# Low parts of expert weights 9 and 11 formed by TensorE and ScalarE instead of VectorE, and the mask of tile 2 made earlier

## The chip, the cores and the metric

The kernel runs on one core of a Trainium2 chip. The metric is the device time of one execution in microseconds (us), the median of three runs. The profiled execution is a single one; its span is counted from its first recorded instruction to the last, and what lies around the span makes up the rest of its time.

## The reference

`x` has 1354 rows of 256. The first half is a graph attention layer over a 0/1 matrix `adj` (1354 x 1354), the second a feed-forward layer with a shared part and 8 experts.

```python
def gnn(inp, adj, W, a, wtrans):            # inp = layernorm(x)
    h = inp @ W
    e = leaky_relu(h @ a[:F] + (h @ a[F:]).T, 0.2)
    att = softmax(where(adj > 0, e, NEG_INF), axis=1)
    neg = -softmax(where(adj > 0, -e, NEG_INF), axis=1)
    return elu(concatenate([att @ inp, neg @ inp], axis=1) @ wtrans)
x = x + gnn(...)
flat = layernorm(x) * ln_scale + ln_bias
out_shared = swiglu(flat @ shared_in_w.T) @ shared_out_w.T + shared_out_b
# 2 groups of 4 experts: the best group, in it the best 2 experts, weights comb
h_expert = swiglu(flat @ expert_in_w.T)
routed = cnt @ expert_out_bias
for e in range(8):
    routed = routed + comb[:, e:e + 1] * (h_expert @ expert_out_weight[e].T)
return x + out_shared + routed
```

## The kernel before

The rows are worked through in 11 tiles of 124 rows (the last has 114). Each engine has its own list of instructions, written out by hand and run in that order; semaphores tie the lists together. One tile goes through these stages:

- ScalarE makes the mask of the tile (`mask`, lines 599 and 601) from a slab of `adj`; VectorE reduces over it twice (`prepare_max`, line 915) and forms the row shifts in `mcol` (`prepare_shift`, to line 929); TensorE transposes these into a PSUM bank (`mrow_part`, line 1276) and ScalarE copies them out (`mrow_copy`, line 671). ScalarE also makes 11 `ramps` (line 656).
- TensorE multiplies mask and shifts into the two score banks, banks 0 and 1 of PSUM (`shifts`, line 1285; `q_ps`); VectorE adds the ramps (`scores`, line 942), ScalarE takes the exponentials and their float16 high parts, GpSimd the low parts (`lows`, line 539), and TensorE multiplies them with the values (`attend`, lines 1297 to 1302).
- The tail of the tile, on VectorE: `tail_start` (lines 950 to 960, with the minimum for the elu in line 956), then the exponential of the elu on ScalarE (`elu_part`, line 675), then `tail_middle` (line 965 on) and `tail_end` (line 977), which gives `y`. In it GpSimd makes the reciprocal of the deviation (`rstd`, line 518).
- TensorE transposes `y` (`flat_transposes`, line 1310); then come the logits (line 1316), the hidden layers (`hidden`, line 1338), the transposed counts (`counts`, line 1344), their copy (`cnt_copy`, ScalarE, line 703), the shared output (`shared_out`, lines 1355 to 1360) and four pairs of experts (`expert_pair`, lines 1374 to 1378).

In the general loop, `tile(t)`, the attention of tile t and the feed-forward part of tile t-1 are interleaved.

Every product with weights is made in float16 from a high and a low part, so each of the 14 weight blocks of 128 x 1024 (`weights[0]` to `weights[13]`) has to be split once: hi = float16(256 w), lo = float16(256 w - hi). The float32 block comes by DMA into one of six `stage` buffers. Blocks 6 to 9 are the first four slices of the output weights of experts 0 to 3, blocks 10 to 13 those of experts 4 to 7. Before the change blocks 2, 3 and 5 are split by GpSimd; 10 and 12 by ScalarE (high part and scaled copy, lines 613 and 615, `weight_scaled`) with the low part on GpSimd (line 534); all the others by ScalarE (high, line 606, `weight_hi`) and VectorE (low, line 832, `weight_lo`).

The last of this splitting falls into `first_tile`, a stretch written for the feed-forward part of tile 0 together with the end of the attention of tile 1 and the preparation of tile 2. Three lists matter there.

- ScalarE: ... `weight_hi(9)`, `hid_high(0, 0)`, `tanhs(0, 1)`, `cnt_copy(0)`, `weight_hi(11)`, `hid_high(0, 1)`, `weight_hi(13)`, `mask(2)`, `weight_scaled(12)`, `ramps(2)`, `mrow_copy(2)`, `elu_part(1)`. (`hid_high`, line 695, makes the high part of the hidden activations.)
- VectorE: ... `swiglu(0, 1)` (lines 1030 and 1034), `weight_lo` of 9, 11 and 13, then `prepare` of tile 2, `add_shared(0)` (line 1040), `tail_start(1)`, `add_pair(0, 0)` (lines 1058 and 1061), `tail_middle(1)`, `add_pair(0, 1)`, `tail_end(1)`.
- TensorE: ... `hidden(0, 1)`, `attend(1, 2)`, `counts(0)`, `shared_out(0)`, `first_high` of pairs 0 and 1 (line 1388), `first_h_low` of both (line 1396), `first_weight_low` of both (line 1404), `mrow_part(2)`, the same three for pair 2, and then `tile(2)` with `shifts(2, 0)` and `flat_transposes(1)`.

`first_weight_low` waits for the low parts of its four blocks, `first_h_low` for GpSimd's low part of the hidden activations (`hid_low`, line 548). GpSimd's list there is `weight_low(10)`, `hid_low(0, 1)`, a wait for `mcol` of tile 2, `weight_low(12)`, `rstd(1)`.

Of the kernel before, what the change touches and what calls it, by code (L numbers as in the profile page):

```python
# [19 lines left out]
P = 128  # L20
F32 = mybir.dt.float32
F16 = mybir.dt.float16
# [24 lines left out]
def gnn_moe_kernel(nc, x, adj, gat_w, gat_a, wtrans, ln_pair, sh_in, sh_out, sh_out_b,  # L47
# [18 lines left out]
    STAGES = 6  # L66
# [14 lines left out]
    with ExitStack() as ctx:  # L81
        def sb(name, shape, dt=F32):
            return ctx.enter_context(nc.sbuf_tensor(name, shape, dt))

        def sem(name):
            return ctx.enter_context(nc.semaphore(name))
# [19 lines left out]
        bias_parts = sb("bias_parts", [P, C], F16)  # L106
        ident_b = sb("ident_b", [P, P], BF16)
        ident_h = sb("ident_h", [P, P], F16)
        ident_f = sb("ident_f", [P, P])
        t_parts = sb("t_parts", [P, T, 3], BF16)  # L110
        t_rows = sb("t_rows", [3, NP], BF16)
# [86 lines left out]
        V_BANK = [0, 5, 4, 6, 7, 5, 4, 6, 7, 5, 4]  # L198
        v_ps = [psum[:, n, :] for n in V_BANK]
        mrow_ps = f_ps[1].bitcast(F16)  # L200
        first_mrow_ps = acc_ps[1].bitcast(F16)
        fill_ps = f_ps[1]
        t_rows_ps = psum[:, 2:4, :].rearrange("p b n -> p (b n)").bitcast(BF16)
# [7 lines left out]
        small_in = sem("small_in")  # L211
        staged = [sem(f"staged{n}") for n in range(STAGES)]
        x_pad = sem("x_pad")
        zeros = sem("zeros")
        fill_ready = sem("fill_ready")
        consts = sem("consts")
# [140 lines left out]
        weights = weight_list()  # L357
        BY_POOL = [2, 3, 5, 10, 12]
        BY_ACT_POOL = [10, 12]
        BY_ACT_DVE = [n for n in range(len(weights)) if n not in BY_POOL]  # L360

        def low_done(eng, n):

            if n in BY_POOL:
                eng.wait_ge(w_lo_pool, BY_POOL.index(n) + 1)
            else:
                eng.wait_ge(w_lo, BY_ACT_DVE.index(n) + 1)

        def high_done(eng, n):

# [11 lines left out]
        def flat_free(ap):  # L382

            return ap if len(ap.shape) == 2 else ap.rearrange("p a b -> p (a b)")
# [78 lines left out]
        def _(pool):  # L463
# [7 lines left out]

            nc.gpsimd.memset(ident_b[:, :], 0.0)
            nc.gpsimd.memset(ident_h[:, :], 0.0)
            nc.gpsimd.memset(neg_half[:, :], -0.5)
            link(nc.gpsimd.memset(ident_f[:, :], 0.0))
            for m in (ident_f, ident_b, ident_h):
                nc.gpsimd.affine_select(out=m[:, :], in_=m[:, :], compare_op=ALU.not_equal, fill=1.0, base=0,
                                        pattern=[[-1, P]], channel_multiplier=1)
            nc.gpsimd.memset(minus_big[:, :], -BIG)
            pool.wait_ge(zeros, 1)  # L480
            for s in range(2):
# [109 lines left out]
        def _(act):  # L591
# [11 lines left out]
            def weight_hi(n):  # L603
                src, hi, _ = weights[n]
                act.wait_ge(staged[n % STAGES], 16 * (n // STAGES + 1))
                nc.scalar.activation(flat_free(hi), stage[:, n % STAGES, :], ACT.Copy, scale=W_SCALE).then_inc(w_hi, 1)

            def weight_scaled(n):
# [5 lines left out]
                act.wait_ge(w_hi_pool, k + 1)  # L614
                nc.scalar.activation(st, st, ACT.Copy, scale=W_SCALE).then_inc(w_scaled, 1)

            def normalise(t):

                act.wait_ge(normed0, t + 1)
                nc.scalar.activation(inp[:, t, :], xall[:, t, :], ACT.Identity, bias=norm0[:, 1, t:t + 1],  # L620
                                     scale=norm0[:, 0, t:t + 1]).then_inc(inp_ready, 1)
# [79 lines left out]
            def cnt_copy(t):  # L701
                act.wait_ge(cnt_tr, t + 1)
                nc.scalar.activation(cnt_t[:, :], cnt_ps[:, 0:P], ACT.Copy).then_inc(cnt_copied, 1)
# [9 lines left out]
            def first_tile():  # L713
                flat_part(0)
                exps(1, 2)
                highs(1, 2)
                weight_hi(7)
                weight_hi(8)
                route_exp(0)
                weight_scaled(10)  # L720
                tanhs(0, 0)
                weight_hi(9)
                hid_high(0, 0)
                tanhs(0, 1)
                cnt_copy(0)
                weight_hi(11)
                hid_high(0, 1)
                weight_hi(13)
                mask(2)
                weight_scaled(12)  # L730
                ramps(2)
                mrow_copy(2)
                elu_part(1)
# [87 lines left out]
        def _(dve):  # L821
# [242 lines left out]
            def first_tile():  # L1064
                gate(0)
                weight_lo(7)
                weight_lo(8)
                swiglu(0, 0)
                gate_end(0)
                swiglu(0, 1)  # L1070
                weight_lo(9)
                weight_lo(11)
                weight_lo(13)
                prepare_start(2)
                prepare_max(2, 0)
                prepare_max(2, 1)
                prepare_shift(2)
                add_shared(0)
                tail_start(1)
                add_pair(0, 0)  # L1080
                tail_middle(1)
                add_pair(0, 1)
                tail_end(1)
                add_pair(0, 2)
# [107 lines left out]
        def _(pe):  # L1192
# [205 lines left out]
            def first_weight_low(p, first_weight):  # L1398
# [5 lines left out]
                    ins = mm(bank, lhsT=h_hi[:, 1, k, :], rhs=ew[:, 1, k, cols], start=False, stop=(k == KH - 1))  # L1404
                ins.then_inc(pair_mm, 1)

            def first_tile():
                attend(1, 0)
                shifts(1, 2)
                flat_transposes(0)  # L1410
                attend(1, 1)
                gate_logits(0, logit_ps)
                pe.wait_ge(rows_done, 3)
                low_done(pe, 1)
                low_done(pe, 2)
                hidden(0, 0)
                low_done(pe, 3)
                low_done(pe, 4)
                hidden(0, 1)
                attend(1, 2)  # L1420
                counts(0)
                low_done(pe, 5)
                pe.wait_ge(bias_done, 2)
                shared_out(0)
                first_high(0, 6)
                pe.wait_ge(cnt_copied, 1)
                first_high(1, 6)
                first_h_low(0)
                first_h_low(1)
                first_weight_low(0, 6)  # L1430
                first_weight_low(1, 6)
                mrow_part(2)
                pe.wait_ge(so_used, 1)
                first_high(2, 10)
                first_h_low(2)
                first_weight_low(2, 10)

            def tile(t, more):
                f = t - 1
                shifts(t, 0)  # L1440
                flat_transposes(f)
                pe.wait_ge(mrow_ready, t + 1)
                expert_pair(f - 1, 3)
                shifts(t, 1)
                gate_logits(f, logit_ps)
                hidden(f, 0)
                attend(t, 0)
                shifts(t, 2)
                hidden(f, 1)
                counts(f)  # L1450
                attend(t, 1)
                shared_out(f)
                attend(t, 2)
                expert_pair(f, 0)
                if more:
                    mrow_part(t + 1)
                expert_pair(f, 1)
                expert_pair(f, END_ORDER[0][2] if t_is_end(t) else 2)
# [99 lines left out]
```

## Time and profile before

| | |
|---|---|
| median of 3 runs | 350.06 us (349.93 to 350.45) |
| profiled execution: its time | 350.08 us |
| profiled execution: its span | 348.3 us |
| TensorE busy | 329.4 us (95% of the span) |
| VectorE busy | 283.1 us (81%) |
| ScalarE busy | 209.5 us (60%) |
| GpSimd busy | 145.6 us (42%) |

PE is TensorE's matrix unit, PEld its loading of weights (which runs beside it), DVE VectorE, ACT ScalarE, POOL GpSimd. A busy share is an average over stages; which engine ends last in a stage is read from the order of time.

### The profile page before, as it was taken

The page shows a single profiled execution, that of the slowest core. Times are in us where ns is not written, and L with a number is a line of the kernel's source. Part 1 is how long each engine was busy: PE and PEld are TensorE (multiplying, and loading weights), DVE is VectorE, ACT ScalarE, POOL GpSimd, SP SyncE. Part 2 cuts the span into 40 slices and gives each one's busy share as a digit, 9 for nine tenths or more (in the row PEclk, how much of TensorE's full clock was granted, in tenths as well). Part 3 has the DMA queues.
Part 4 walks back from the last instruction along what each step waited for, and adds up shares of the span by engine and source line. Part 5 has one row for each costly group of instructions (what it writes and reads, how often), then busy time and mean ns, then how long its engine had stood idle before and what let it go on. Part 6 is the DMA issues. An engine that isn't in the chain of part 4 may idle for free.

```text
span 348.3 us, 7648 instructions
## 1 busy us (share of the span) xinstructions
PE 329.4 (95%) x2935; PEld 232.0 (67%) x2936; DVE 283.1 (81%) x731; ACT 209.5 (60%) x394; POOL 145.6 (42%) x143
## 2 busy tenths in 40 slices
PE   7999967976699999999999999999999999999996
PEld 3554545842496696696696696696696696696663
DVE  7786988999889689689689689689689689685474
ACT  3879987878495395395395395395395395361130
POOL 7657623662254264264264264264264264261120
PEclk9989999999999999999999999999999999999999
DMA  7992952222030030030030030030030000000000
GB/s 242 298 261 66 240 146 64 62 60 77 3 94 0 2 95 1 2 94 0 2 94 1 2 94 1 1 94 2 0 87 3 0 16 2 0 18 3 12 5 13
DMA packets 10392, 19.64 MB, mean 56 GB/s; under 512 B 2100, under 2 KB 7460, under 8 KB 10356
## 3 DMA queue, kind: packets, MB, share of 16 engines
q1 hardware_dynamic: 10356, 19.15, 20.0%
q8 instruction: 23, 0.38, 0.5%
q14 instruction: 13, 0.11, 0.1%
HBM read 17.75 MB, written 1.39 MB: 55 GB/s over the span
## 4 chain that ended last, share of the span: by engine, by line
PE 79%; DVE 10%; ACT 5%; issue 3%; POOL 2%; DVEq 0%; POOLq 0%
PE psum L1338 15%; PE psum L1374 10%; PE psum L1375 10%; PE psum L1378 10%; PE psum L1302 7%; PE psum L1297 6%; PE psum L1298 6%; PE psum L1285 3%; DVE ew L832 2%; PE psum L1231 2%; PE psum L1355 1%; PE psum L1359 1%; PE psum L1356 1%; POOL work L539 1%; PE psum L1316 1%
## 5 line engine op out<-in xcount | busy, mean ns | idle before, releaser
L539 POOL TENSOR_TENSOR work<-work 128x992 f16<-128x992 f32 (+3 forms) x33 | 70.8, 2144 | 43.3 <-ACT work L666 42.8
L1375 PE MATMUL psum<-ew,h_hi 128*128 128x512 f16 x164 | 62.1, 379 | 0.0
L1374 PE MATMUL psum<-ew,h_hi 128*128 128x512 f16 x164 | 62.1, 379 | 0.0
L1338 PE MATMUL psum<-flat_hi,in_hi 128*128 128x124 f16 (+1 forms) x352 | 57.9, 217 | 0.3 <-POOL flat_lo L543 0.3
L1338 PE MATMUL psum<-flat_hi,in_lo 128*128 128x124 f16 (+1 forms) x352 | 57.9, 217 | 0.0
L1338 PE MATMUL psum<-flat_lo,in_hi 128*128 128x124 f16 (+1 forms) x352 | 57.9, 217 | 0.0
L1297 PE MATMUL psum<-v_hi,work 128*128 128x257 f16 x242 | 54.8, 273 | 0.2 <-ACT work L666 0.2
L1298 PE MATMUL psum<-v_lo,work 128*128 128x256 f16 x242 | 54.8, 273 | 0.0
L548 POOL TENSOR_TENSOR h_lo<-hid,h_hi 128x496 f16<-128x496 f32 (+1 forms) x22 | 30.7, 1396 | 37.0 <-ACT h_hi L695 37.0
L1058 DVE SCALAR_TENSOR_TENSOR acc_o<-psum,comb,acc_o 128x256 f32<-128x256 f32 x43 | 20.8, 484 | 28.8 <-PE psum L1378 28.1
L1378 PE MATMUL psum<-ew,h_lo 128*128 128x512 f16 x164 | 42.1, 379 | 0.0
L942 DVE TENSOR_TENSOR work<-psum,ramp 128x496 f32<-128x496 f32 (+3 forms) x66 | 38.1, 619 | 4.0 <-PE psum L1285 3.8
L661 ACT ACTIVATE work<-work 128x992 f32<-128x992 f32 (+3 forms) x33 | 31.4, 950 | 16.1 <-DVE work L942 16.1
L682 ACT ACTIVATE flat<-psum,lnsb 128x128 f32<-128x128 f32 x22 | 8.9, 453 | 50.9 <-PE psum L1310 50.9
L656 ACT ACTIVATE ramp<-s_row,t_ramp 128x124 f32<-128x124 f32 (+1 forms) x121 | 36.3, 383 | 0.0
L915 DVE CUSTOM_DVE_ANT_0 ttr_out<-madj,t_row 128x1354 bf16<-128x1354 bf16 x22 | 35.9, 1633 | 0.0
L1338 PEld LDWEIGHTS psum<-flat_hi,in_hi 128*128 128x128 f16 x352 | 35.2, 100 | 0.6 <-issue 0.4
L1338 PEld LDWEIGHTS psum<-flat_lo,in_hi 128*128 128x128 f16 x352 | 34.4, 98 | 0.2
L1338 PEld LDWEIGHTS psum<-flat_hi,in_lo 128*128 128x128 f16 x352 | 34.4, 98 | 0.0
L1302 PE MATMUL psum<-v_hi,work 128*128 128x257 f16 x242 | 32.1, 272 | 0.2 <-POOL work L539 0.2
L666 ACT ACTIVATE work<-work 128x992 f16<-128x992 f32 (+3 forms) x33 | 31.6, 956 | 1.0
L1378 PEld LDWEIGHTS psum<-ew,h_lo 128*128 128x128 f16 x164 | 16.0, 98 | 19.3
(196 smaller groups left out, 667.5 us busy)
## 6 DMA issues: line engine op xcount, KB each, us to landing
adj_sb<-adj SPq DMA_DIRECT2D x11, 592.4 KB
stage<-ex_out SPq DMA_DIRECT2D x8, 512.0 KB, 4.8
out<-acc_o SPq DMA_DIRECT2D x11, 112.0 KB
xall<-x SPq DMA_DIRECT2D x1, 1120.0 KB
xall<-x SPq DMA_DIRECT2D x2, 512.0 KB, 4.9
stage<-sh_in SPq DMA_DIRECT2D x2, 512.0 KB, 10.1
stage<-ex_in SPq DMA_DIRECT2D x2, 512.0 KB, 11.6
adj_sb<-adj SPq DMA_DIRECT2D x10, 63.5 KB
```

The source lines that it names most:

```text
L539: nc.gpsimd.tensor_tensor(scored(p_lo[:, u], t, u), scored(prob[:, u % 2], t, u), scored(p_hi[:, u], t, u), ALU.subtract).then_inc(plo_don ...
L656: nc.scalar.activation(ramp[:, j, 0:r], s_row[:, i], ACT.Relu, bias=t_ramp[:, j:j + 1], scale=1.0 - SLOPE).then_inc(ramp_ready, 1)
L666: nc.scalar.activation(scored(p_hi[:, u], t, u), scored(prob[:, u % 2], t, u), ACT.Copy).then_inc(phi_done, 1)
L915: prep.link(nc.vector.tensor_tensor_reduce(out=ttr_out[:, :], in0=madj[t % 2][:, 0:N], in1=t_row[:, 0:N], scale=1.0, scalar=-2 * BIG, op0= ...
L942: nc.vector.tensor_tensor(o3, q3, ramp[:, j0:j0 + n, 0:rows(t)], ALU.subtract if s else ALU.add).then_inc(z_done, 1)
L1297: mm(acc_ps[s][:, 0:VW], lhsT=p_hi[:, u, s, i], rhs=v_hi[:, j0 + j, s, 0:VW], start=(j0 + j == 0), stop=False)
L1298: mm(acc_ps[s][:, 0:C], lhsT=p_hi[:, u, s, i], rhs=v_lo[:, j0 + j, s, :], start=False, stop=False)
L1302: ins = mm(acc_ps[s][:, 0:VW], lhsT=p_lo[:, u, s, j * P:(j + 1) * P], rhs=v_hi[:, j0 + j, s, 0:VW], start=False, stop=(j0 + j == T - 1))
L1338: ins = mm(bank[:, c * P:c * P + rows(t)], lhsT=a[:, w, k, cols], rhs=b[:, k, 0:rows(t)], start=(n == 0), stop=(n == len(terms) - 1))
L1374: mm(bank, lhsT=h_hi[:, 1, k, :], rhs=ew[:, 0, k, cols], start=(k == 0), stop=False)
L1375: mm(bank, lhsT=h_hi[:, 1, k, :], rhs=ew[:, 1, k, cols], start=False, stop=False)
L1378: ins = mm(bank, lhsT=h_lo[:, 1, k, :], rhs=ew[:, 0, k, cols], start=False, stop=(k == KH - 1))
```

## The change

VectorE no longer forms the low parts of blocks 9 and 11. TensorE multiplies the staged float32 block with a float32 identity into the two score banks (1024 columns, two products of 512), adds the product of the float16 high part with a diagonal of -1/256 (two products of 512 again), and ScalarE multiplies what stands in the banks by 256 and writes it out as float16. The diagonal is made by GpSimd at the start. ScalarE's list is reordered: `mask(2)` stands ahead of `hid_high(0, 1)`, `weight_hi(11)` behind it, and the two `weight_rest` copies stand ahead of and behind `weight_hi(13)`.

```diff
+        minus_ident = sb("minus_ident", [P, P], F16)
+        rest_ps = psum[:, 0:2, :].rearrange("p b n -> p (b n)")
...
+        BY_PE = [9, 11]
         BY_ACT_DVE = [n for n in range(len(weights)) if n not in BY_POOL]
+        BY_DVE = [n for n in BY_ACT_DVE if n not in BY_PE]
...
+            elif n in BY_PE:
+                eng.wait_ge(w_lo_act, BY_PE.index(n) + 1)
             else:
-                eng.wait_ge(w_lo, BY_ACT_DVE.index(n) + 1)
+                eng.wait_ge(w_lo, BY_DVE.index(n) + 1)
...
+            nc.gpsimd.memset(minus_ident[:, :], 0.0)
...
+            nc.gpsimd.affine_select(out=minus_ident[:, :], in_=minus_ident[:, :], compare_op=ALU.not_equal, fill=-1.0 / W_SCALE, base=0,
+                                    pattern=[[-1, P]], channel_multiplier=1)
...
+            def weight_rest(n):
+                _, _, lo = weights[n]
+                act.wait_ge(w_rest, BY_PE.index(n) + 1)
+                nc.scalar.activation(flat_free(lo), rest_ps, ACT.Copy, scale=W_SCALE).then_inc(w_lo_act, 1)
...
                 cnt_copy(0)
+                mask(2)
+                hid_high(0, 1)
                 weight_hi(11)
-                hid_high(0, 1)
+                weight_rest(9)
                 weight_hi(13)
-                mask(2)
+                weight_rest(11)
                 weight_scaled(12)
...
                 swiglu(0, 1)
-                weight_lo(9)
-                weight_lo(11)
                 weight_lo(13)
...
+            def weight_rest_whole(n):
+
+                pe.wait_ge(staged[n % STAGES], 16 * (n // STAGES + 1))
+                pe.wait_ge(z_done, 4 * NU)
+                after(pe, w_lo_act, BY_PE.index(n))
+                st = stage[:, n % STAGES, :]
+                for a in (0, 512):
+                    mm(rest_ps[:, a:a + 512], lhsT=ident_f[:, :], rhs=st[:, a:a + 512], start=True, stop=False)
+
+            def weight_rest_high(n):
+                _, hi, _ = weights[n]
+                high_done(pe, n)
+                for a in (0, 512):
+                    ins = mm(rest_ps[:, a:a + 512], lhsT=minus_ident[:, :], rhs=flat_free(hi)[:, a:a + 512], start=False, stop=True)
+                ins.then_inc(w_rest, 1)
...
                 attend(1, 2)
+                weight_rest_whole(9)
                 counts(0)
+                weight_rest_high(9)
...
                 first_h_low(0)
+                weight_rest_whole(11)
+                weight_rest_high(11)
                 first_h_low(1)
...
             def tile(t, more):
                 f = t - 1
+                if isinstance(t, int) and t == 2:
+                    pe.wait_ge(w_lo_act, len(BY_PE))
```

## Rows read from the trace of the kernel before

**Rows 1.** Windows: busy us (instructions) of each engine, granted clock, DMA share, GB/s
```profile
core 0: us, PE busy (x) PEld busy (x) DVE busy (x) ACT busy (x) POOL busy (x), PEclk, DMA share, GB/s
90.85:345.42 254.57, 254.57 (x2357) 186.89 (x2357) 204.51 (x553) 140.99 (x275) 98.11 (x66) 1.00 0.09 25
```

**Rows 2.** Timeline, TensorE: start us, us, engine, line, out<-in [idle before <-releaser]
```profile
71.48 0.82 PE L1302 MATMUL psum<-v_hi,work 128*128 128x257 f16 x6
72.49 0.22 PE L1344 MATMUL psum<-ident_h,cnt 128*128 128x128 f16 x1 [0.19 <-DVE cnt L1011]
...
76.22 1.90 PE L1388 MATMUL psum<-ew,h_hi 128*128 128x512 f16 x8 [0.86 <-ACT h_hi L695]
...
84.67 0.28 PE L1276 MATMUL psum<-ident_h,mcol 128*128 128x128 f16 x2 [2.62 <-DVE mcol L929]
...
90.85 0.44 PE L1310 MATMUL psum<-ident_f,tail_sb 128*128 128x128 f32 x2 [2.67 <-DVE tail_sb L977]
```

**Rows 3.** Timeline, VectorE, 75 to 112 us
```profile
75.43 5.15 DVE L832 SCALAR_TENSOR_TENSOR ew<-stage,ew 128x1024 f16<-128x1024 f32 x3
80.52 1.56 DVE L915 CUSTOM_DVE_ANT_0 ttr_out<-madj,t_row 128x1354 bf16<-128x1354 bf16 x1
...
86.15 0.82 DVE L956 TENSOR_SCALAR tail_sb<-tail_sb 128x256 f32<-128x256 f32 x1
...
88.26 0.41 DVE L965 SCALAR_TENSOR_TENSOR tail_sb<-tail_sb 128x256 f32<-128x256 f32 x1
...
90.40 0.40 DVE L977 TENSOR_SCALAR tail_sb<-tail_sb,mv 128x256 f32<-128x256 f32 x1
...
111.13 0.29 DVE L956 TENSOR_SCALAR tail_sb<-tail_sb 128x256 f32<-128x256 f32 x1
```

**Rows 4.** Timeline, ScalarE, 73 to 88 us
```profile
73.37 0.27 ACT L703 ACTIVATE cnt_t<-psum 128x128 f16<-128x128 f16 x1
73.53 1.06 ACT L606 ACTIVATE ew<-stage 128x1024 f16<-128x1024 f32 x1
75.55 0.62 ACT L695 ACTIVATE h_hi<-hid 128x496 f16<-128x496 f32 x1 [0.97 <-DVE hid L1034]
76.07 1.04 ACT L606 ACTIVATE ew<-stage 128x1024 f16<-128x1024 f32 x1
77.02 1.32 ACT L599 ACTIVATE madj<-adj_sb 124x1354 bf16<-124x1354 f32 x1
...
79.70 1.04 ACT L613 ACTIVATE ew<-stage 128x1024 f16<-128x1024 f32 x1
80.77 1.06 ACT L615 ACTIVATE stage<-stage 128x1024 f32<-128x1024 f32 x1
81.73 3.27 ACT L656 ACTIVATE ramp<-s_row,t_ramp 128x124 f32<-128x124 f32 x11
84.99 0.39 ACT L671 ACTIVATE mrow<-psum 128x256 f16<-128x256 f16 x1
87.00 0.42 ACT L675 ACTIVATE tail_sb<-tail_sb 128x256 f32<-128x256 f32 x1 [1.63 <-DVE tail_sb L956]
```

**Rows 5.** Timeline, GpSimd, 2 to 85 us
```profile
2.31 0.29 POOL L477 TENSOR_SCALAR_AFFINE_SELECT ident_h<-ident_h 128x128 f16<-128x128 f16 x1
...
5.07 0.23 POOL L506 TENSOR_SCALAR norm<-mv 128x2 f32<-128x2 f32 x1 [0.74 <-DVE mv L849]
...
74.16 2.13 POOL L534 TENSOR_TENSOR ew<-stage,ew 128x1024 f16<-128x1024 f32 x1
76.25 2.12 POOL L548 TENSOR_TENSOR h_lo<-hid,h_hi 128x496 f16<-128x496 f32 x1
84.69 2.13 POOL L534 TENSOR_TENSOR ew<-stage,ew 128x1024 f16<-128x1024 f32 x1 [6.33 <-DVE mcol L929]
```

**Rows 6.** Single lines over the whole run: duration ns min/median/max, first and last start
```profile
L1316 PEld LDWEIGHTS psum<-gates,flat x44: 188/192/192, 64.0 to 333.4; 128*128 128x128 f32 x44
L1316 PE MATMUL psum<-gates,flat x44: 175/258/258, 64.2 to 333.5; 128*128 128x10 f32 x44
L1239 PE MATMUL psum<-ga_sb,work x8: 167/251/251, 12.5 to 13.2; 128*128 128x2 f32 x8
L832 DVE SCALAR_TENSOR_TENSOR ew<-stage,ew x6: 1210/1584/2419, 61.9 to 79.4; 128x1024 f16<-128x1024 f32 x6
L711 ACT ACTIVATE s_row<-psum x1: 857/857/857, 60.8 to 60.8; 128x842 f32<-128x842 f32 x1
L644 ACT ACTIVATE t_row<-psum x1: 1281/1281/1281, 19.5 to 19.5; 128x1354 f32<-128x1354 f32 x1
L548 POOL TENSOR_TENSOR h_lo<-hid,h_hi x22: 1057/1132/2115, 73.1 to 336.0; 128x496 f16<-128x496 f32 x20, 128x456 f16<-128x456 f32 x2
```

More of the change, by code:

```diff
@@ L213, in gnn_moe_kernel @@
         x_pad = sem("x_pad")
+        w_rest = sem("w_rest")
+        w_lo_act = sem("w_lo_act")
         zeros = sem("zeros")
```

## The prediction

> **What bounds the kernel now.** I read the busy times by window first. From 90.85 us, where TensorE transposes `y` of tile 1, to 345.42 us it is busy for 254.57 of 254.57 us at full clock [rows 1]. Nothing in that stretch waits, so whatever moves the transpose at 90.85 moves the end by as much, and nothing after it can take anything back. The question is therefore only when `y` of tile 1 comes. TensorE waits 2.67 us for it, and 2.62 us a little earlier for `mcol` [rows 2].
>
> The timelines of the other engines say what is late. VectorE runs without a gap from its three low parts (75.43, 5.15 us together) through the two reductions over the mask (80.52), the tail (line 956 at 86.15, line 965 at 88.26) to `y` at 90.40 [rows 3]. ScalarE keeps up beside it: mask done about 79.8, `mrow_copy` at 84.99, and the elu exponential at 87.00, which ended at 87.42, 0.84 us before line 965 asked for it [rows 3, 4]. So VectorE's list bounds this stretch and ScalarE's is under one microsecond behind it.
>
> **Prices of the new pieces.** A float32 product leaves two records per call: line 1316 has 44 records for 11 x 2 calls, line 1239 has 8 for 4 [rows 6]. Such a record takes 251 ns with 2 columns and 258 ns with 10, so 0.875 ns a column, 2.1 cycles at 2.4 GHz; 512 columns are 0.43 us a record, 0.86 us a call, 1.72 us for the two calls of a block. Bounds: float16 products of 512 columns stand 0.215 us apart (8 in 1.90 us less the overhang of the last, [rows 2]), so if a call cost only two of these it would be 0.43 us a call, 0.86 us a block; if none of the four loads of 0.192 us [rows 6] were hidden, 1.72 + 0.77 = 2.5 us a block. I take 1.72, since the slope is measured on this very kind. The two float16 products of the high part are 0.43 us.
>
> The Trainium skill ("TensorE: Matmul & The Clock Gate", section on weight-path perf modes) says that fast weight load is off for float32. The 192 ns loads here agree with that. With them hidden under 0.43 us of streaming the sum stays; exposed, it is the rival further down.
>
> `weight_rest` on ScalarE reads 1024 columns of PSUM; the neighbours are 842 columns in 0.86 us and 1354 in 1.28 us [rows 6], which gives 1.01 us, and as one instruction follows another about 0.09 us before it has ended (76.07 + 1.04 against 77.02, [rows 4]), 0.93 us in the queue. GpSimd's memset and diagonal at the start cost at most 0.29 us each, 0.58 us together, against 0.74 us in which it waits for VectorE before 5.07 [rows 5]; I take nothing, and without that cover it would be 0.6. No DMA is added. The next `adj` slab may start a little earlier since `mask(2)` frees its buffer sooner, which nothing needs.
>
> **What it does to the order.** What is removed from VectorE is two of three low parts, at 5.15 less the undisturbed 1.21 of the third [rows 3, 6], 3.9 us. But block 13 stays on VectorE, ahead of the reductions over the mask, and its high part comes from ScalarE, where it now stands behind more work. I follow ScalarE's list step by step.
>
> 1. TensorE ends `attend(1, 2)` at 71.48 + 6 x 0.11 = 72.14 (six records in 0.82 us, the last 0.27 long, so 0.11 apart, [rows 2]). `weight_rest_whole(9)` stands there now (its block and the score banks are long ready), so `counts(0)` moves from 72.49 to 72.14 + 1.72 = 73.86, and ends at 74.08. Queued behind it on ScalarE is `cnt_copy`: 74.12 in place of 73.37.
> 2. `mask(2)` starts 0.16 later, at 74.28; it takes 77.02 to 79.70, 2.68 us [rows 4]. So `hid_high(0, 1)` starts at 76.96 and ends at 77.58; before it ended at 76.17. The wait for `hid` that it had (0.97 us) is used up by the mask.
> 3. `weight_hi(11)` 77.48, `weight_rest(9)` 78.43, `weight_hi(13)` 79.38 to 80.42. Before, the latter ended at 77.11.
> 4. VectorE, idle since 75.5, makes the low part of block 13 from 80.46 to 81.7. The first reduction starts at 81.65 in place of 80.52: 1.13 us later. That is the first result: freed of 3.9 us of work, VectorE reaches its reductions later than before, since it now waits for ScalarE.
> 5. TensorE: `first_high` of pairs 0 and 1 starts at 77.63, takes 8 x 0.215 = 1.72; `first_h_low(0)` 0.86 (GpSimd's low part is ready by 78.8); then `weight_rest_whole(11)` from 80.21 to 81.93 and the high part to 82.36, which ends at 82.53. Block 9's copy ended at 79.4, so its wait for the banks costs nothing.
> 6. ScalarE stands waiting from 80.4 for this: `weight_rest(11)` starts at 82.57, `weight_scaled(12)` at 83.50, the ramps (81.73 - 79.70 = 2.03 later) at 85.53, `mrow_copy` (3.26 later) at 88.79, `elu_part(1)` at 89.08 to 89.50. Behind `mrow_copy` waits `shifts(2, 0)` on TensorE, which is in front of the transpose, but it is 0.4 us long and done by 89.7.
> 7. VectorE's tail by its own list: reductions 1.13 us later, line 956 at 87.28. GpSimd's `weight_low(12)`, released by ScalarE at 85.6, runs to 87.8, and line 956 ends after it (see below), at 87.94 in place of 86.97: line 965 could start 0.97 us later than before, at 89.23. The elu comes at 89.54 and is later. So line 965 starts at 89.54 against 88.26, **1.28 us late**, and `y` and the transpose with it, at 92.1. The other two rows in between (`rstd` on GpSimd, `add_pair`) keep their distances.
>
> The profiled execution takes 350.08 us, of which the span is 348.3; 350.08 + 1.28 = 351.4. The median before, 350.06, is the same within 0.02, so 351.4 stands for the median too. Of what is lost, 0.75 us come from `counts` behind the float32 products and the rest from two copies on ScalarE and the wait in step 6.
>
> **Where VectorE and GpSimd meet.** The three low parts took 5.15 us, not 3 x 1.21 = 3.63, and GpSimd's `hid_low` beside them 2.12 us and not its usual 1.13 [rows 3, 5, 6]. Line 956 took 0.82 us at 86.15 and 0.29 at 111.13 [rows 3]; beside the first, GpSimd ran from 84.69 to 86.82 [rows 5]. The stretches are as long as if each engine had waited for the other's instruction to end, and I reckon both ways: with such a wait line 956 is held to GpSimd's end, without it line 965 could start 0.3 us sooner; either way the elu is later, so only the second rival hangs on it. The Trainium skill ("SBUF — State Buffer", section "Who interferes with whom") calls the shared port pair an exclusive lock for VectorE instructions with two SBUF inputs or in a two-port mode; by that rule the trace agrees, and the low part of block 13 with GpSimd idle beside it takes the bare 1.21 us.
>
> **Rivals.**
>
> Not slower: the float32 products are cheap (0.86 us a block). For: a float16 pair costs that, and the slope rests on 8 columns. Against: the slope itself. Then `counts` ends at 73.22, before ScalarE wants it, step 3 ends at 79.67, and the reductions start only 0.35 us later; `weight_rest(11)` starts at 80.87 and the elu ends at 87.8. GpSimd's `weight_low(12)` would run about 84.0 to 86.1 and be over when line 956 comes at 86.50, which then takes 0.29 in place of 0.82: 0.35 - 0.53 = -0.18, 349.9 us. It decides where a block costs less than about 1.0 us on TensorE. If the stretch of line 956 is not gone with GpSimd, it is +0.35, 350.4.
>
> Faster, as the change says: VectorE's list is 3.9 us shorter. For: it bounded the stretch without a gap. That needs `weight_hi(13)` done before 79.3 (80.52 less the 1.23 us from its end to the reductions in step 4), and with every wait at zero the list from 73.53 gives 2.68 + 0.52 + 0.95 + 0.93 + 1.04, which ends at 79.65. Only if that order did not hold, as if the copies cost ScalarE next to nothing, would ScalarE's whole list without waits let the elu end at 86.5, 1.7 us early: 348.4.
>
> Dearer: the loads of float32 weights are exposed (2.5 us a block). Step 1 and step 5 each get 0.77 longer, both on ScalarE's path: 1.28 + 1.54 = 2.8, 352.9. For: 192 ns each is long. Against: the four records of line 1239 and their loads overlap.
>
> **How the numbers follow.** My sum (1.28, with an error of half a microsecond from the overheads between engines) 0.68: 350.9 to 351.9. Dearer 0.13, cheap products 0.14, faster 0.05. This measurement can tell about 0.2%, 0.7 us, from no change. Slower by more: 0.66 of the first and all of the dearer, 0.79; the same: cheap products and the lower edge, 0.16; faster 0.05. The range for 8 in 10 takes in the cheap and most of the dearer: 350.0 to 353.0.
>
> **What would show it.** Right: in the changed profile each float32 record of 512 columns stands 0.43 us from the next; `cnt_t` is copied at about 74.1; VectorE is idle some 5 us before its one low part, which waits for ScalarE and starts at 80.5; ScalarE waits about 2 us for TensorE before its second copy from PSUM; the elu exponential starts about 89.1 straight after `mrow_copy`, line 965 waits for it, and TensorE transposes at 92.1 with no wait after. Wrong: float32 records 0.2 us apart, or line 965 released by VectorE's own list, or any wait of TensorE after the transpose.

## The result and the profile after

| | before | after |
|---|---|---|
| median, runs side by side | 350.00 us (6 runs, 348.25 to 351.79) | 352.20 us (6 runs, 351.34 to 353.73) |
| ratio to before, 95% interval | | 1.0078 (1.0043 to 1.0113) |
| profiled execution, its span | 350.08, 348.3 | 352.97, 351.3 |

The changed kernel is slower, by less than 1%. The time forecast was 351.4, in a range of 350.0 to 353.0; the executions overlap between the kernels, and the same changed kernel measured again (a_same, below) gave 1.0051 (1.0025 to 1.0078). A ratio is the recorded comparison of the executions and not the quotient of the two medians, which is 1.0063 here and lies within the interval.

Windows of the changed kernel, cut at TensorE's first transpose of `y` (tile 0, from here on A), at its second (tile 1, B; line 1326 now, 1310 before) and at the last product of the shared output; the last window lies inside the second. Columns as in [rows 1].

```profile
60.81:92.09 31.28, 25.82 (x212) 16.73 (x212) 24.60 (x57) 23.10 (x39) 12.30 (x8) 1.00 0.19 56
92.09:348.23 256.14, 256.13 (x2356) 187.33 (x2357) 204.37 (x553) 140.95 (x275) 98.01 (x66) 0.99 0.09 25
93.15:96.60 3.45, 3.45 (x10) 1.22 (x8) 0.96 (x2) 2.70 (x4) 0.95 (x2) 0.51 0.02 5
```

These two distances take the result apart. From A to B: 31.28 us, before 90.85 - 61.10 = 29.75, so 1.53 later. From B to the end: 256.14 against 254.46 before (90.85 to a last shared product at 345.31), 1.68 longer although TensorE is busy throughout in both [rows 1]: from about 93.1 to 96.6 it ran at 0.51 of full speed, its level of 1.2 GHz. A itself came 0.29 earlier, as it varies from run to run. 1.53 + 1.68 - 0.29 = 2.92, the difference of the spans (3.0) within rounding.

TensorE in the timeline of the changed kernel; these rows answer [rows 2].

```profile
71.19 0.82 PE L1318 MATMUL psum<-v_hi,work 128*128 128x257 f16 x6
71.85 1.88 PE L1430 MATMUL psum<-stage,ident_f 128*128 128x512 f32 x4
73.57 0.22 PE L1360 MATMUL psum<-ident_h,cnt 128*128 128x128 f16 x1
...
77.33 1.90 PE L1404 MATMUL psum<-ew,h_hi 128*128 128x512 f16 x8 [1.51 <-ACT h_hi L711]
...
79.94 1.88 PE L1430 MATMUL psum<-stage,ident_f 128*128 128x512 f32 x4
81.65 0.59 PE L1436 MATMUL psum<-ew,minus_ident 128*128 128x512 f16 x2
...
92.09 0.44 PE L1326 MATMUL psum<-ident_f,tail_sb 128*128 128x128 f32 x2 [2.62 <-DVE tail_sb L995]
92.37 0.38 PE L1390 MATMUL psum<-ew,h_hi 128*128 128x512 f16 x1
92.58 0.38 PE L1391 MATMUL psum<-ew,h_hi 128*128 128x512 f16 x1
...
93.31 0.63 PE L1390 MATMUL psum<-ew,h_hi 128*128 128x512 f16 x1
93.74 0.63 PE L1391 MATMUL psum<-ew,h_hi 128*128 128x512 f16 x1
```

The four float32 records of a block hold TensorE for 73.57 - 71.85 = 1.72 us. Behind the transpose the float16 products stand first 0.21 us apart (92.37, 92.58), then 0.43 (93.31, 93.74).

ScalarE and VectorE, the rows that answer [rows 4] and [rows 3]:

```profile
73.82 0.28 ACT L719 ACTIVATE cnt_t<-psum 128x128 f16<-128x128 f16 x1 [0.64 <-PE psum L1360]
74.00 1.32 ACT L610 ACTIVATE madj<-adj_sb 124x1354 bf16<-124x1354 f32 x1
...
76.68 0.60 ACT L711 ACTIVATE h_hi<-hid 128x496 f16<-128x496 f32 x1
...
82.28 1.02 ACT L631 ACTIVATE ew<-psum 128x1024 f16<-128x1024 f32 x1 [2.21 <-PE psum L1436]
...
88.69 0.40 ACT L691 ACTIVATE tail_sb<-tail_sb 128x256 f32<-128x256 f32 x1
```

```profile
80.11 1.22 DVE L850 SCALAR_TENSOR_TENSOR ew<-stage,ew 128x1024 f16<-128x1024 f32 x1 [4.89 <-ACT ew L617]
81.26 1.56 DVE L933 CUSTOM_DVE_ANT_0 ttr_out<-madj,t_row 128x1354 bf16<-128x1354 bf16 x1
...
86.91 0.85 DVE L974 TENSOR_SCALAR tail_sb<-tail_sb 128x256 f32<-128x256 f32 x1
...
89.12 0.43 DVE L983 SCALAR_TENSOR_TENSOR tail_sb<-tail_sb 128x256 f32<-128x256 f32 x1
...
90.71 0.48 DVE L1076 SCALAR_TENSOR_TENSOR acc_o<-psum,comb,acc_o 128x256 f32<-128x256 f32 x1 [0.29 <-issue]
```

VectorE, with two low parts less, stands idle for 4.89 us and then makes the third; its reductions start 20.45 us behind A (before 80.52 - 61.10 = 19.42). ScalarE waits 2.21 us for TensorE before its second copy. Line 983 (965 before), for which the forecast had a wait for the elu, has no wait in its row: the elu ended at 88.69 + 0.40 = 89.09, 0.03 us before it.

### The profile page after: what moved, and what is told of

Its sections match the earlier page's. It is cut to its first block, busy times and chain, and to the rows that moved or that the text cites. A ratio compares the mean times of both kernels' runs of the same rounds, so it can differ in the third digit from the quotient of the medians.

```text
span 351.3 us, 7677 instructions
## 1 busy us (share of the span) xinstructions
PE 335.0 (95%) x2947; PEld 234.3 (67%) x2948; DVE 279.2 (79%) x729; ACT 211.1 (60%) x396; POOL 144.8 (41%) x145
## 4 chain that ended last, share of the span: by engine, by line
PE 81%; DVE 7%; ACT 6%; issue 3%; POOL 2%; DVEq 0%; POOLq 0%
PE psum L1354 16%; PE psum L1394 10%; PE psum L1391 10%; PE psum L1390 10%; PE psum L1318 7%; PE psum L1314 6%; PE psum L1313 6%; PE psum L1301 3%; PE psum L1247 2%; PE psum L1371 1%; PE psum L1375 1%; PE psum L1372 1%; POOL work L550 1%; PE psum L1332 1%; DVE work L960 1%
## 5 line engine op out<-in xcount | busy, mean ns | idle before, releaser
L559 POOL TENSOR_TENSOR h_lo<-hid,h_hi 128x496 f16<-128x496 f32 (+1 forms) x22 | 29.7, 1349 | 38.4 <-ACT h_hi L711 38.4
```

## The experiments

Three theories were kept apart. Order: ScalarE's list, and what it waits for on TensorE, delays B by about 1.3 us. Clock: what is lost beyond that is a stretch at half clock. Price: the float32 products as such are the cost. A to B measures the first without the second, since TensorE waits for `y` ahead of B in every kernel and a stretch at half clock before that wait only shortens it; B to the end measures the second without the first. A label that starts with a_ is the changed kernel with the edit named, one with b_ the kernel before.

| kernel | A to B | B to end | executions, median us | ratio to before (95%) |
|---|---|---|---|---|
| before | 29.75 | 254.46 | 6, 350.00 | |
| after | 31.28 | 256.14 | 6, 352.20 | 1.0078 (1.0043 to 1.0113) |
| b_same | 29.74 | 254.46 | 12, 349.73 | 0.9998 (0.9968 to 1.0029) |
| a_same | 31.28 | 256.14 | 12, 351.47 | 1.0051 (1.0025 to 1.0078) |
| a_fill | 31.30 | 254.45 | 12, 351.36 | 1.0031 (1.0009 to 1.0053) |
| b_fill | 29.75 | 254.45 | 12, 349.77 | 0.9982 (0.9957 to 1.0008) |
| a_counts_first | 30.53 | 254.46 | 12, 349.74 | 1.0007 (0.9981 to 1.0034) |
| a_only_13 | 31.68 | 256.14 | 4, 353.23 | 1.0110 (1.0067 to 1.0154) |
| a_13_first | 28.88 | 254.45 | 12, 349.18 | 0.9993 (0.9963 to 1.0023) |
| a_13_first_fill | 28.86 | 254.46 | 12, 348.63 | 0.9946 (0.9919 to 0.9974) |
| b_mask_first | 29.77 | 254.45 | 10, 349.86 | 1.0008 (0.9976 to 1.0041) |
| a_half | 30.41 | 257.33 | 10, 351.59 | 1.0029 (0.9990 to 1.0068) |
| a_length | 30.92 | 254.45 | 10, 350.61 | 1.0028 (0.9999 to 1.0056) |
| b_elu_late | 30.59 | 254.45 | 8, 350.79 | 1.0029 (0.9992 to 1.0066) |

The distances come from one profile each; they repeat to 0.01 to 0.02 us (before and b_same, after and a_same), while the times of one kernel scatter over 3 to 4 us. So the order of the lists is judged by A to B, and the times by their intervals.

**Again, and again before.** 

> The changed kernel once more, beside the kernel before on the same chip. Theory (order of the lists): 1.2 to 1.5 us later at the transpose of tile 1's y, in every execution. Theory (clock): the further 1.75 us of the changed kernel's profile came from TensorE at half clock from about 93.1 to 96.6 us, which falls in some executions and not in others. Together: the ratio to the kernel before between 1.0035 and 1.010, single executions in steps of about 1.7 us, with a lower mean granted clock where they are longer. Rival (the change costs 3 us in every execution, whatever the clock): no step, and a ratio near 1.0086.

> The kernel before once more, for a second profile of it and as a measure of the comparison itself. Ratio 1.000 within its interval; distance between the transposes of tiles 0 and 1 29.75 us; half clock, if the profile shows any, lies ahead of the first transpose or right behind the second, and each such stretch costs about 1.7 us. If the clock theory holds, the transposes keep their distance whatever the clock did elsewhere.

A to B repeated for both. The 12 executions of a_same lay between 350.53 and 353.05, seven of them between 351.31 and 351.57, with a mean of 351.75 against 350.05 for 35 of the kernel before: 1.7 us, little more than the 1.53 of the order. The steps of 1.7 us between single executions that were expected do not stand out. So 3.0 us in every execution is refuted; the first comparison and its profile had fallen high. The executions of the kernel before are themselves spread from 348.2 to 351.9: it loses time to half clock too, in other places. b_same's profile, with no half clock anywhere, has a span of 346.4, that of [rows 1] 348.3, with a mean clock of 0.72 between 20 and 26 us; A lies at 59.24 in the one and at 61.10 in the other.

**The fill.** Products without a use keep TensorE busy while it waits for `y`.

```diff
                 shifts(t, 0)
+                if isinstance(t, int) and t == 2:
+                    keep_busy(10)
                 flat_transposes(f)
```

> The changed kernel with 10 products of constants (512 columns each, 2.15 us together, results unused) on TensorE in front of the transpose of tile 1's y, in the 2.6 us in which it waits for y. Clock theory: the stretch after the transpose runs at full clock in every execution, the transpose stays at about 92.1 us, and what is left against the kernel before is the 1.2 to 1.5 us of order minus what the kernel before itself loses by the clock there: ratio 1.000 to 1.004. Rival (the low clock came from something else than the idle time, or is chance): half clock after the transpose is seen here too and the ratio stays at 1.006 to 1.010. Rival (the fill itself delays the transpose): it starts later than 92.3.

> The kernel before with the same 10 products of constants in front of the transpose of tile 1's y. If its own idle time there (2.67 us) costs it the clock in some executions, it gets faster by up to 0.5% in the median and spreads less; if it never falls there, ratio 1.000. Transpose at about 90.9 us either way.

In the changed kernel with the fill TensorE waits 0.49 us ahead of B where it waited 2.62, B stays in its place, and what follows runs at full clock:

```profile
93.26 0.44 PE L1326 MATMUL psum<-ident_f,tail_sb 128*128 128x128 f32 x2 [0.49 <-DVE tail_sb L995]
```

```profile
93.26:347.71 254.45, 254.45 (x2356) 186.90 (x2357) 204.65 (x553) 140.99 (x275) 98.14 (x66) 1.00 0.09 25
```

The mean fell from 351.75 to 351.04, the median by 0.1 only; in the kernel before the mean fell from 350.05 to 349.45. Both have the sign of the clock theory, and neither is clear of its interval. One more sign: the fastest execution of the kernel before in that session, 348.24, plus the 1.53 of the order is 349.8. None of the 18 executions of the changed kernel without a fill (after, a_same) came below 350.5; with the fill three of 12 did, the fastest at 349.70. That fits a fall behind B in nearly every execution without a fill, but does not show it.

In the three profiles with a fill there is no half clock behind B; of the 11 without, four have it (after, a_same, a_only_13, a_half), all of the changed kind. a_fill's own profile shows half clock elsewhere, ahead of A (from about 50 to 57 us, besides a stretch in 20 to 27 us), which nothing here touches. The Trainium skill ("TensorE: Matmul & The Clock Gate", section "What's actually happening") calls the slow clock the default that activity releases; the trace agrees as far as that the falls behind B came with waits of TensorE of 2.62 to 3.04 us ahead of it, in the changed kernel 1.0 us into the work that followed. But the kernel before waited 2.67 us there and kept its clock in two profiles of two, and a_counts_first (below) waited 2.63 us and kept it too, so the idle time there doesn't decide it by itself.

Nor are the kernels of the kind before free of falls in this stretch. In b_mask_first and b_elu_late (below) TensorE waited 2.45 and 2.63 us for `mcol` and then ran at 0.51 of full speed from about 84.4 to 87.8 us, between A and B. Two rows of b_mask_first:

```profile
85.53 1.91 PE L1404 MATMUL psum<-ew,h_hi 128*128 128x512 f16 x4
...
89.13 0.44 PE L1310 MATMUL psum<-ident_f,tail_sb 128*128 128x128 f32 x2 [0.99 <-DVE tail_sb L977]
```

The four products of the first row take 1.91 us in place of 1.03 in b_same. It cost nothing there, since TensorE had to wait for `y` anyway: its wait ahead of B was 0.99 us in place of 2.67, and A to B stayed at 29.77. What a fall costs depends on whether a wait follows it.

**Step 1 undone.**

```diff
-                weight_rest_whole(9)
                 counts(0)
+                weight_rest_whole(9)
                 weight_rest_high(9)
```

> The changed kernel with the transposed counts of tile 0 ahead of the two float32 products of block 9 instead of behind them. Order theory (step 1 of the prediction): the copy of the counts on ScalarE moves back by 0.7 us, the mask, the copies and the reductions with it, but the second product on TensorE then starts 0.6 to 0.7 earlier too, so the transpose of y comes 0.6 to 0.8 us earlier than in the changed kernel: ratio to the kernel before 0.2% lower than the changed kernel's. Rival (only the wait of ScalarE for the second block counts): no change of the transpose by more than 0.2 us.

0.75 us came back (31.28 to 30.53). Half of the cost by order was the transposed counts behind 1.72 us of float32 products. The ratio fell to 1.0007 and the mean of the executions from 351.75 to 350.03, 1.7 us and so more than the order gives; this profile has no half clock behind B, but how much of the rest is the clock is not shown.

**Two paths.** ScalarE's list in the changed kernel (lines left out are unchanged; the list by which the semaphores are counted, left out here, follows the new order):

```diff
                 hid_high(0, 1)
+                weight_hi(13)
                 weight_hi(11)
                 weight_rest(9)
-                weight_hi(13)
                 weight_rest(11)
                 weight_scaled(12)
```

> The changed kernel with ScalarE's high part of block 13 ahead of block 11's and of the first copy from PSUM; the second copy still stands ahead of the scaled copy of block 12. Theory of two paths: VectorE's reductions over the mask come about 1.8 us earlier than in the changed kernel, and the transpose of y does not come earlier, since the exponential of the elu stands in ScalarE's list behind the second copy (distance between the transposes of tiles 0 and 1: 31.2 to 31.6 us; changed kernel 31.28, before 29.75). Rival (VectorE's late reductions set y): the distance falls to about 29.7.

VectorE and GpSimd in this kernel:

```profile
78.73 1.56 DVE L933 CUSTOM_DVE_ANT_0 ttr_out<-madj,t_row 128x1354 bf16<-128x1354 bf16 x1
...
84.36 0.29 DVE L974 TENSOR_SCALAR tail_sb<-tail_sb 128x256 f32<-128x256 f32 x1
...
88.73 0.43 DVE L983 SCALAR_TENSOR_TENSOR tail_sb<-tail_sb 128x256 f32<-128x256 f32 x1 [2.70 <-ACT tail_sb L691]
```

```profile
85.08 2.13 POOL L545 TENSOR_TENSOR ew<-stage,ew 128x1024 f16<-128x1024 f32 x1 [7.37 <-ACT stage L626]
```

The reductions start 18.69 us behind A, 1.76 earlier than in the changed kernel, and the transpose comes 0.40 later: VectorE then waits 2.70 us for the elu. Here ScalarE's path alone holds `y` back; the rival falls. The four timed executions are too few to say how much more their median (353.23) means.

The same rows tell of the meeting of VectorE and GpSimd: the minimum for the elu, which takes 0.82 to 0.85 us wherever GpSimd's low part of block 12 is under way, takes 0.29 here, where that starts later, at 85.08. Where they meet, the minimum ends 0.15 us after GpSimd's instruction (before: 86.97 and 86.82; after: 87.76 and 87.61), as if it had waited for it. By the Trainium skill ("SBUF — State Buffer", section "Who interferes with whom") whichever engine issues first has the shared port pair for its whole instruction; these rows agree.

> The changed kernel with the counts ahead of the float32 products of block 9, ScalarE's high part of block 13 directly behind that of the hidden activations, and the scaled copy of block 12 ahead of the second copy from PSUM (it fills the time in which ScalarE waits for TensorE). Theory of two paths: both are shortened; reductions about 1.4 us before those of the kernel before, elu exponential ended about 0.6 us before that of the kernel before and then the later of the two, distance between the transposes 28.3 to 28.8 us (before 29.75): ratio to the kernel before about 0.9965. Rival (products on TensorE cost more than VectorE is relieved of): distance not under 29.7, ratio 1.0 or more.

It adds to a_only_13 the counts ahead of the products and the scaled copy of 12 ahead of `weight_rest(11)`. A to B is 28.88, 0.87 better than before and 2.4 better than the changed kernel, just outside the forecast of 28.3 to 28.8; the 0.36 us that a_length explains (below) are more than the miss. ScalarE waits 0.53 us for TensorE in place of 2.21. All the float32 products are still there at full price, so their price as such is not what made the changed kernel slower. The median is lower than before by 0.7 us, the ratio not resolved from 1.

> The kernel with the counts first, block 13 first and the scaled copy of block 12 ahead of the second copy, with 10 products of constants on TensorE in front of the transpose of tile 1's y, where it waits 2.12 us. The fill needs 2.15 us, so the transpose comes 0 to 0.2 later (distance 28.9 to 29.1), and the clock cannot fall over that wait. Clock theory: median 0.3 to 0.8 us below the same kernel without the fill (349.18), about 348.6. Rival (falls of the clock come from other stretches): no gain.

This is the one kernel that beats both: 348.63 us, 0.9946 (0.9919 to 0.9974). A to B is no longer than without the fill; the transpose was not delayed. It is 0.5 us below the same kernel without fill in the median and 1.0 in the mean (348.46 and 349.44), the largest of the three effects of a fill; but the two were timed on different chips, and the intervals of their ratios overlap, so the gain by the fill alone is not resolved. How much of it is the clock behind B is not shown, as the one profile of a_13_first has no fall there.

**The mask alone.** The order of `mask(2)` from the change, in the kernel before, all low parts on VectorE. 

> The kernel before with one part of the change: ScalarE makes mask(2) ahead of hid_high(0, 1) and weight_hi(11); all low parts stay on VectorE. The mask is then ready well before VectorE wants it, but the high parts of 11 and 13 come later, so the last low part ends later by 0.2 to 0.5 us: distance between the transposes 30.0 to 30.2 (before 29.75), ratio about 1.001. Rival (the mask was what VectorE waited for): distance below 29.6.

A miss: 29.77, nothing moved. The high parts came later as said, but the low parts then met GpSimd less (2.79 us for the last two, after 0.43 of waiting, in place of 3.28), and the reductions start 19.42 us behind A as before. The earlier mask is worth nothing, since VectorE has the low parts ahead of it.

**Cheap products.**

```diff
-                for a in (0, 512):
-                    mm(rest_ps[:, a:a + 512], lhsT=ident_f[:, :], rhs=st[:, a:a + 512], start=True, stop=False)
+                mm(rest_ps[:, 0:512], lhsT=ident_f[:, :], rhs=st[:, 0:512], start=True, stop=False)
...
-                    ins = mm(rest_ps[:, a:a + 512], lhsT=minus_ident[:, :], rhs=flat_free(hi)[:, a:a + 512], start=False, stop=True)
+                    ins = mm(rest_ps[:, a:a + 512], lhsT=minus_ident[:, :], rhs=flat_free(hi)[:, a:a + 512], start=(a == 512), stop=True)
```

> The changed kernel with only the first 512 columns of blocks 9 and 11 taken through the float32 identity product (the other half of these low parts is then only the negated high part): each block costs TensorE 0.86 us less. This is the prediction's case of cheap products. Order theory: counts, mask and the reductions come 0.8 us earlier, the second copy from PSUM 1.6 us earlier, GpSimd's low part of block 12 is over before the minimum for the elu, which takes 0.29 us in place of 0.85, and VectorE's list sets y again: distance between the transposes 29.5 to 29.8 (changed kernel 31.28, before 29.75), ratio 0.999 to 1.003. Rival (the price of the products is not what costs): distance above 30.5.

A to B is 30.41, outside both expectations, between the two. VectorE in this kernel:

```profile
80.55 1.56 DVE L933 CUSTOM_DVE_ANT_0 ttr_out<-madj,t_row 128x1354 bf16<-128x1354 bf16 x1
...
86.19 0.83 DVE L974 TENSOR_SCALAR tail_sb<-tail_sb 128x256 f32<-128x256 f32 x1
...
88.30 0.41 DVE L983 SCALAR_TENSOR_TENSOR tail_sb<-tail_sb 128x256 f32<-128x256 f32 x1
...
89.88 0.48 DVE L1076 SCALAR_TENSOR_TENSOR acc_o<-psum,comb,acc_o 128x256 f32<-128x256 f32 x1 [0.29 <-issue]
```

VectorE's list sets `y` again (the elu had ended at 87.51), and the reductions are 0.29 us later than before, as reckoned (0.35). But line 974 took 0.83 and not 0.29. GpSimd's `weight_low(12)` stands behind a wait for `mcol` of tile 2, so it can't start before `mcol` (84.73 here) however early its data is, and then it meets that line; only where its data is late, as in a_only_13, does it miss it. And 0.36 us are lost behind line 983. 0.29 + 0.36 is the 0.66 us by which A to B is longer than before, within rounding: the step from 31.28 to 30.41 is what that half of the float32 products had cost through the order. TensorE lost 2.87 us to half clock behind B in this profile (257.33 against 254.46), which is no part of A to B.

**The gap of 0.3 us.** In every kernel of the changed kind so far the addition of a pair behind the tail's statistics starts late, without a cause in the profile; in none of the kind before.

```diff
                 swiglu(0, 1)
+                for k, n in enumerate((9, 11)):
+                    dve.wait_ge(w_hi, BY_ACT_DVE.index(n) + 1)
+                    nc.vector.memset(spare[:, k:k + 1], 0.0)
                 weight_lo(13)
```

> The changed kernel with two waits and two one-element memsets on VectorE where the low parts of 9 and 11 stood, so that its list is as long as in the kernel before. The pair addition behind the tail's statistics starts 0.29 us late in every kernel of the changed kind, without a wait that the profile shows, also where VectorE did not wait for the elu; in no kernel of the kind before. Theory (it hangs on the place in VectorE's list, two instructions earlier): the gap goes, distance between the transposes of tiles 0 and 1 30.9 to 31.0 us. Rival (it hangs on something else): 31.28, gap of 0.29.

> The kernel before with two useless copies on ScalarE (2816 and 1024 columns, about 3.5 us) between mrow_copy(2) and elu_part(1), so that VectorE has to wait for the exponential of the elu, as in the changed kernel. Line 965 should start about 0.8 us later than before. Theory (the gap ahead of the pair addition hangs on the place in the list): no gap, distance between the transposes 30.5 to 30.6. Rival (it comes from VectorE having waited for the elu): a gap of 0.3 and 30.9.

The changed kernel with its list on VectorE filled up to the old length:

```profile
88.98 0.15 DVE L990 TENSOR_SCALAR mv<-mv 128x1 f32<-128x1 f32 x1
89.06 0.48 DVE L1077 SCALAR_TENSOR_TENSOR acc_o<-psum,comb,acc_o 128x256 f32<-128x256 f32 x1
```

The kernel before with a late elu:

```profile
87.47 0.43 DVE L968 SCALAR_TENSOR_TENSOR tail_sb<-tail_sb 128x256 f32<-128x256 f32 x1 [0.75 <-ACT tail_sb L675]
...
88.61 0.15 DVE L974 TENSOR_SCALAR mv<-mv 128x1 f32<-128x1 f32 x1
88.69 0.48 DVE L1061 SCALAR_TENSOR_TENSOR acc_o<-psum,comb,acc_o 128x256 f32<-128x256 f32 x1
```

Both show no gap, at 30.92 and 30.59 us. It hangs on the place in VectorE's list, not on waiting for the elu: a_half has the gap without such a wait, b_elu_late the wait without the gap. With two instructions less ahead of it A to B is 0.36 us longer. What happens at that place no row names; that stays open.

## Why the prediction was right or wrong

Direction, place and most of the size of the delay of B were right. Two things were not in the sum, a gap of 0.4 us and the clock; one rival's mechanism was wrong, and one reason, that the elu alone sets `y`, did not hold. Times of the profile are compared with A as the zero, A being 61.10 before and 60.81 after.

- Price of the float32 products: 1.72 us a block, measured 1.72 and 1.71. Neither the 0.86 nor the 2.5 holds; the weight loads are hidden. The working under it was not as exact as its result: 512 columns at its slope of 0.875 ns are 0.45 us a record, not 0.43.
- GpSimd's diagonal at the start, taken at nothing: A lies at 59.24 in b_same and at 59.26 in a_same, neither with half clock ahead of it.
- Step 1, counts: `cnt_t` 0.74 us late (13.01 against 12.27 behind A), said 0.75; a_counts_first gave 0.75 back.
- Steps 2 to 4: low part of 13 at 80.11 + 0.29 = 80.40 (said 80.46), reductions at 81.55 (said 81.65), 1.03 late where 1.13 was said. VectorE's idle time of 4.89 us and its cause are as forecast.
- Steps 5 and 6: second copy at 82.57 (said 82.57), wait of 2.21 (about 2), elu started at 88.98 (said 89.08).
- Step 7: line 965 (983 now) 1.15 us late, said 1.28. That it would wait for the elu, later than VectorE's own list by 0.3 us, did not hold, and the prediction had named "line 965 released by VectorE's own list" as a sign of being wrong: the row of line 983 has no wait. The elu ended at 89.09 and line 983 started at 89.12, while the addition ahead of it (88.65, 0.48 long) would have let it start at about 89.05 too. The two paths were level, so VectorE's late reductions alone would have given nearly the whole 1.15. a_only_13 shows ScalarE's path alone, a_half VectorE's alone.
- "The other two rows in between keep their distances" failed: from line 965 to 977 it was 2.14 us and is 2.51, the 0.37 of the gap. 1.15 + 0.37 = 1.52 is the measured delay of B (1.53); the forecast was 1.28. A step sized too long by 0.13 made up for part of a gap that nobody had reckoned with; that the sum came so close is in part luck.
- TensorE does not wait after B, in any profile, so B's delay is carried to the end in full. But "at full clock" was taken over from one profile of before: the changed one lost 1.68 us there. The sum held no term for it, and the range covered it only by being wide. On the average over executions, 1.7 us between the means of a_same and before, what it adds is small, as the kernel before loses time to half clock too.
- Rival "not slower": with half the products the reductions are late by 0.29 (said 0.35), but its gain of 0.53 at line 956 can't come, since `weight_low(12)` waits for `mcol` ahead of it in GpSimd's list. That wait stands in the list of GpSimd under the kernel before, and the prediction missed it; step 7's "released by ScalarE at 85.6" was near the time (85.48, which is 85.77 with the shift of A), but the trace names `mcol` as the releaser, which ended at 85.37, 0.03 us after ScalarE's scaled copy.
- Rival "faster": the list of ScalarE held, as argued. Rival "dearer": excluded by the 1.72.
- `mask(2)` ahead of the rest: the later high parts that step 2 reckons with cost nothing while all low parts are on VectorE (b_mask_first).

## What to carry to other kernels

Taking work off the engine that bounds a stretch helps only if the work left on it doesn't wait for the engine that took over: here VectorE lost 3.9 us of work and started its next step 1.0 us later, because the one low part left to it waited for a high part that ScalarE now made 3.3 us later, behind the mask and a copy out of PSUM. Moving that high part to the front, short transposes ahead of long products and independent copies into the wait for TensorE made the distance from A to B 2.4 us shorter than in the change as made, and 0.9 us shorter than without it; in the executions a gain over the kernel before is resolved only together with the fill (0.9946). Where the times scatter by more than the effect, distances between two instructions in the profile, cut so that changes of clock fall outside or end in a wait, tell orders apart to some hundredths of a microsecond.

## What the runs showed that was not expected

- One kernel's executions on one core lie over 4 us apart (348.12 to 352.53 for the kernel before), in good part by TensorE's half clock: over four sessions its 20 executions with a mean granted clock of 1.00 have spans of 346.4 to 347.4 us, its 8 with 0.985 spans of 348.6 to 350.8. A fall costs about 1.7 us where TensorE is busy throughout (3.45 us at 0.51 of full speed), once 2.87, and nothing where a wait for `y` takes it up. Ahead of A it fell in 20 to 27 us in some profiles, between 48 and 57 us in others, in others not at all.
- An instruction on VectorE can start 0.3 us late by its place in the list alone; two more instructions ahead of it took that away (31.28 to 30.92 us from A to B).
- A float32 product of 512 columns is two records, and each takes 0.43 us, with its weight load of 0.19 hidden.
